# A graph layer and a routed feed-forward layer: Pool's drain at block ends, one copy of the counts, twelve last gathers, a smaller bias tile and 20 added matmuls

**Profiler page.** One profiled execution on the slowest core, in us unless ns is written; L12 is line 12 of the kernel. 1 busy time (PEld: TensorE's weight loads), 2 busy tenths in 40 slices (PEclk: granted clock), 3 DMA queues, 4 the chain that ended last, 5 costly groups with the idle time before them and its releaser, 6 DMA issues. The chain is left out here.

```text
span 3237.4 us, 56761 instructions
## 1 busy us (share of the span) xinstructions
PE 2529.6 (78%) x9025; PEld 1725.8 (53%) x9025; DVE 2112.1 (65%) x9709; ACT 1912.2 (59%) x4950; POOL 1912.8 (59%) x1951
## 2 busy tenths in 40 slices
PE   6937777777777777777777677775895999999997
PEld 5724444434344434434444343442684888888886
DVE  6766666666666666666666666674794666666665
ACT  3646566566666566566566566675883555555554
POOL 4077777777777777777777777777272222222222
PEclk8967666677766677677666767777656999999999
DMA  6666666566666666666555555544484212222210
GB/s 196 198 191 172 171 171 171 162 181 171 171 168 171 168 171 171 172 171 175 150 158 158 157 158 159 159 123 119 144 270 115 61 49 52 71 59 69 73 32 15
DMA packets 439742, 459.05 MB, mean 142 GB/s; under 512 B 88524, under 2 KB 370179, under 8 KB 439487
## 3 DMA queue, kind: packets, MB, share of 16 engines
q0 software_dynamic: 109776, 244.14, 27.8%
q1 hardware_dynamic: 302731, 186.22, 20.2%
q10 hardware_dynamic: 26980, 26.23, 2.6%
HBM read 388.31 MB, written 76.38 MB: 144 GB/s over the span
## 5 line engine op out<-in xcount | busy, mean ns | idle before, releaser
L619 POOL DMA_INDIRECT gathered<-node_rows,chunk_src x1616 | 1546.7, 957 | 492.3 <-issue 440.8
L1019 PE MATMUL sums<-gathered,onehot 128*128 128x257 f32 x3328 | 1439.0, 563 | 455.7 <-DVE node_sums L870 205.3
L1019 PEld LDWEIGHTS sums<-gathered,onehot 128*128 128x128 f32 x3328 | 779.4, 268 | 930.4 <-issue 397.1
L949 ACT ACTIVATE onehot<-dist,prob,neg_prob 128x128 f32<-128x128 f32 x1664 | 805.8, 484 | 508.2 <-PE sums L1019 501.6
L870 DVE TENSOR_TENSOR node_sums<-sums,node_sums 128x257 f32 x1560 | 648.7, 416 | 71.1 <-DVE node_sums L870 33.9
L938 ACT ACTIVATE dist<-iota,neg_pos 128x128 f32<-128x128 f32 x1664 | 643.8, 387 | 8.2 <-issue 8.1
L1753 POOL DMA_INDIRECT out<-slot_out,slot_rows x128 | 182.7, 1428 | 595.8 <-DVE slot_out L1683 363.9
L718 DVE CUSTOM_DVE_ANT_0 edge_rows<-edge_rows,we_attn 128x128 f32<-128x128 f32 x1568 | 433.2, 281 | 6.6 <-DMA edge_rows<-in_edge_attr 6.6
L1630 DVE TENSOR_TENSOR h_low<-h_raw,h_high 128x492 fp32r<-128x492 f32 x256 | 169.9, 669 | 262.6 <-ACT h_high L1592 262.4
L867 DVE SCALAR_TENSOR_TENSOR node_sums<-node_sums,factor,sums 128x257 f32 x104 | 50.2, 483 | 414.4 <-PE sums L1019 231.0
L1589 ACT ACTIVATE h_raw<-exp_psH,b1s 128x492 f32<-128x492 f32 x256 | 174.0, 680 | 102.5 <-PE exp_psH L1524 92.7
(11 more groups left out here) (230 smaller groups left out, 3132.3 us busy)
## 6 DMA issues: line engine op xcount, KB each, us to landing
edge_rows<-in_edge_attr SPq DMA_DIRECT2D x195, 512.0 KB
gathered<-node_rows,chunk_src POOLq DMA_INDIRECT x1616
w_raw<-in_L_ffn_w SPq DMA_DIRECT2D x16, 1024.0 KB, 9.4
expert_rows<-zeros SPq DMA_DIRECT2D x64, 249.8 KB
slot_rows<-expert_rows SPq DMA_DIRECT2D x31, 499.7 KB
node_rows<-node_row ACTq DMA_DIRECT2D x13, 903.0 KB, 7.9
node_x<-in_x ACTq DMA_DIRECT2D x13, 896.0 KB, 7.0
out<-slot_row SPq DMA_DIRECT2D x13, 896.0 KB, 5.2
```

Of the source, the lines that this page charges most:

```text
L619: pool.indirect_dma_start(rows[i][:, g, 0:W], None, D["table"][:, :], bass.IndirectOffsetOnAxis(of(g), 0)).then_inc(gathered[i], 16)
L949: nc.scalar.activation(onehot[:, g % RING, :], dist[:, g % RING, :], ACT.Relu, scale=neg_prob[i][:, g:g + 1], bias=prob[i][:, g:g + 1]).th ...
L1019: nc.tensor.matmul(sums[g % RING][:, 0:S], onehot[:, g % RING, :], rows[i][:, g, 0:S], start=True, stop=True).then_inc(step_summed, 1)
```

**Old kernel.**

| | before |
|---|---|
| measured, median of 3 | 3239.71 us |
| the profiled execution's own time | 3239.16 us |
| its span | 3237.4 us |
| TensorE's mean granted clock | 0.769 of full |
| busy: PE, DVE, ACT, POOL | 78%, 65%, 59%, 59% |
| edges, first gather to last sum | 168.4 to 2296.6 us |
| routing | 2296.9 to 2457 us |
| experts | 2466.2 to 3237.4 us |
| granted clock, 2320 to 2340 us and 2450 to 2470 us | 0.50 |
| granted clock, 2480 to 2540 us | 1.00 |

**Task.**

```python
# x: 12500 x 256, 200000 edges sorted by dst, edge_attr: 200000 x 128
h  = layernorm(x) @ Wn.T + bn                     # graph layer
e  = edge_attr @ We.T + be
a  = leaky_relu(sum((h[src] + e) * attn, -1), 0.01)
a  = exp(a - segment_max(a, dst)[dst])
a  = a / (segment_sum(a, dst)[dst] + 1e-16)
x  = x + relu(segment_sum(h[src] * a, dst))
t  = layernorm(x)                                 # routed layer, 8 experts
p  = softmax(t @ gate_w + gate_b)
idx, prb = argmax(p), max(p)
pos = (cumsum(one_hot(idx)) * one_hot(idx)).sum(-1) - 1
buf[idx, pos] = t                                 # where pos < 1954, the capacity
y  = relu(buf @ w1 + b1) @ w2 + b2                # w1: 256 x 1024, w2: 1024 x 256 per expert
x  = x + nan_to_num(y[idx, pos] * prb)            # 0 for tokens over the capacity
```

**Change tried.** Five things. The gate bias lies once in each partition (128 x 8) instead of 14 times, and Vector's addition reads it broadcast over the group. The last chunk of edges holds 12 real steps; Pool gathers these alone, and the four padding steps read the last real row. All four blocks end without a drain of Pool. The counts that one group hands to the next went by two copies over a tile `carry`; one copy from the running sums remains, and for the first group none. At the start of the experts TensorE runs 20 matmuls of 492 columns whose results nobody reads.

```diff
+        assert 0 < self.steps - (self.chunks - 1) * CHUNK_STEPS <= CHUNK_STEPS
...
-        block = ctx.enter_context(nc.Block())
+        block = ctx.enter_context(nc.Block(no_gpsimd_drain=True))      # in all four blocks
...
+                    real = z.steps - c * G if isinstance(c, int) and c == C - 1 else G
-                    for g in range(G):
+                    for g in range(real):
...
-            sp.dma_start(T["gate_b"][:], gate_b.rearrange("(a b e) -> a b e", a=1, b=1).to_broadcast([P, 2 * z.turn, z.experts]))\
+            sp.dma_start(T["gate_b"][:], gate_b.rearrange("(a e) -> a e", a=1).to_broadcast([P, z.experts]))\
...
-                    v.wait_ge(gathered[i], 16 * G * (n + 1))
+                    ends_here = isinstance(c, int) and c == C - 1
+                    real = z.steps - c * G if ends_here else G
+                    v.wait_ge(gathered[i], 16 * G * n + 16 * real)
...
-                    nc.vector.tensor_tensor(raw[:], rows[i][:, :, W - 1], aligned[:], ALU.add).then_inc(raw_ready, 1)
+                    op = nc.vector.tensor_tensor(raw[:, 0:real], rows[i][:, 0:real, W - 1], aligned[:, 0:real], ALU.add)
+                    if real < G:
+                        op = nc.vector.tensor_tensor(raw[:, real:G], rows[i][:, real - 1:real, W - 1].to_broadcast([P, G - real]),
+                                                     aligned[:, real:G], ALU.add)
+                    op.then_inc(raw_ready, 1)
...
-                nc.tensor.matmul(sums[g % RING][:, 0:S], onehot[:, g % RING, :], rows[i][:, g, 0:S],
+                at = min(g, z.steps - c * G - 1) if isinstance(c, int) and c == C - 1 else g
+                nc.tensor.matmul(sums[g % RING][:, 0:S], onehot[:, g % RING, :], rows[i][:, at, 0:S],
...
-                nc.vector.tensor_tensor(lg, lg, gb[:, 0:k, :], ALU.add).then_inc(lg_ready, 1)
+                nc.vector.tensor_tensor(lg, lg, gb[:].unsqueeze(1).to_broadcast([P, k, E]), ALU.add).then_inc(lg_ready, 1)
...
-                nc.vector.tensor_copy(hot[:, :, 0], carry[:])
+                if b > 0:
+                    before = sizes[b - 1]
+                    nc.vector.tensor_copy(hot[:, :, 0], hots(before)[1][:, :, before])
...
-                link(nc.vector.tensor_copy(carry[:], cum[:, :, k]))
...
-            link(nc.vector.memset(carry[:], 0.0))
+            link(nc.vector.memset(hots(sizes[0])[0][:, :, 0], 0.0))
...
+            for n in range(WARM):                                      # WARM = 20
+                nc.tensor.matmul(psH[n % HR][:, 0:z.block], F["w1_high"][:, 0, 0:P].bitcast(F32R),
+                                 F["w1_low"][:, 0, 0:z.block].bitcast(F32R), start=True, stop=True)
             turn_rows(0, 0, 0, True)
```

More of the change, by code:

```diff
@@ L603, in edges @@
         no_max = sb("no_max", [1, 1])
-        block = ctx.enter_context(nc.Block())
+        block = ctx.enter_context(nc.Block(no_gpsimd_drain=True))
         @block.gpsimd
@@ L1088, in route @@
         hot_all, cum_all = (sb(n, [P, E * (2 * U + 1)], BF16) for n in ("hot", "hot_sums"))
-        carry = sb("carry", [P, E])
         picked, place, over, slot_f = sb("picked", [P, E, 2 * U]), sb("place", [P, 2 * U]), sb("over", [P, 2 * U]), sb("slot_f", [P, 2 * U])
@@ L1381, in experts @@
     E, NB, K1, K2, TB, PR = z.experts, z.blocks, z.k1, z.k2, 4, z.slot_tile
-    HR, RAW, M, R = 4, 3, 2, z.slot_row
+    HR, RAW, M, R, WARM = 4, 3, 2, z.slot_row, 20
     WEIGHT, MEAN, RSTD, ID = range(z.dim, R)
@@ L1802, in gnn_moe @@
                     "gate_w": right("gate_weights", [P, z.k1, z.experts]),
-                    "gate_b": right("gate_bias", [P, 2 * z.turn, z.experts]),
+                    "gate_b": right("gate_bias", [P, z.experts]),
                 }
```

**Outcome.** Change in run time: -0.79%.

The changed kernel took 3212.91 us (median of 6 runs, 3208.97 to 3217.68) against 3238.32 us before (6 runs, 3236.01 to 3240.38): ratio 0.9921, 95% interval 0.9908 to 0.9934, or 25.4 us less. The forecast was 3231.0 us with 3226.5 to 3235.0 as its range. The profiled execution after took 3217.68 us (span 3215.9 us), the slowest of its six, so that the two traces (spans 3237.4 and 3215.9 us) account for 21.5 us.

What follows compares the result with a forecast made beforehand. Four stages run one after the other, with changes acting at seams or beside stages, and Pool pacing the routing. Drain 7.0 + matmuls 1.5 + copies 0.3 = 8.8 us saved, giving 3231.0 us, between 3226.5 and 3235.0.

Steps and rivals of the forecast that it cites:

- The four gathers and the bias transfer end while Pool waits, and are worth nothing: Behind the edge stage: both changes end within Pool's 29.0 us wait, so they save nothing.
- Pool's 29.0 us of idle time: At the seam behind the edge stage: Pool's wait, taken to hide its drain, the gathers and the bias transfer.
- 6.96 us of the gap behind routing are Pool's drain: Between routing and experts: 10.99 us gap, 4.03 us issue and landing, the other 6.96 us drain, which the change removes.
- no drain is in them: At the kernel's end: the 4.03 us from last scatter to span end seem to be issue and landing only.
- the drain behind the edge stage pays nothing: At the seam behind the edge stage: Pool had waited 29.0 us, so its drain there was hidden.
- The 20 matmuls win 1.5 us through the clock: Start of the experts: first product about 0.4 us late, some ten products save 0.19 us each, net gain 1.5 us.
- the 4.1 us forecast: Start of the experts: PE's clock rises about 4.1 us behind the first matmul, as soon under the added stream.
- it would stay up: Start of the experts: after the added matmuls raise the clock, transposes begin 1.0 us late but run at full clock.
- The copies are worth 0.3 us, since Pool paces the routing: In routing: copies cost Vector 0.2 to 0.6 us per group, but only the first group helps, 0.3 us.

**Why the prediction was wrong.**

The kernel became 25.4 us faster, and 8.8 were forecast. The main cause of the miss is the edge stage, where the forecast had the bias transfer and the four gathers as worth nothing. With these two parts alone the kernel took 3226.23 us against 3237.98, 11.8 us less, nearly half of the whole; the drains of Pool, which the forecast had about right, gave another 8.8 us.

**"The four gathers and the bias transfer end while Pool waits, and are worth nothing": this step failed.** The forecast looked at Pool's 29.0 us of idle time behind its last gather and took everything ahead of it as hidden. But the transfer of the gate bias, 1792 pieces that all read the same 32 bytes, took 21.1 us to land; for 14 us the DMA engines moved 7 GB/s, the gathers that Pool had issued did not land, and Vector, which needs them for the scores of the third last chunk, waited 22.37 us. The last two chunks then took 15.4 and 14.1 us instead of 20, since their gathers had long been issued, and gave part of it back. The small bias tile alone took 3232.61 us, 5.4 us less. Pool's idle time was no slack for what comes ahead of it: it was the length of the work that follows the last gather, plus the rest of this delay (29.90 us from the last gather's start before, 24.82 us with the small tile).

Pool paces the edge stage, a gather each 1.25 us, so that the last gather sets the end once nothing holds it up. Four fewer should then give 5.0 us, and with the small tile they gave 6.4 us (3232.61 to 3226.23; the 1.4 us more are no more than the scatter of the runs), but without it nothing that can be told from none (ratio 0.9996, 0.9986 to 1.0005). Each of the two parts hid some of the other's worth. The traces say the same without the scatter between runs: from the scores of the fourth last chunk to routing it took 86.3 to 87.1 us in three kernels with the old transfer and 16 gathers, 85.7 with 12 gathers alone, 82.1 with the small tile alone, 74.6 with both, and 75.8 us in the changed kernel.

**That it is where the pieces are read, and not their count,** is shown by a kernel with the small tile and an added load of 1792 pieces of 32 bytes from different addresses: that load landed in 5.8 us and the kernel took 3230.7 us. Nor was the old transfer given to a single DMA engine: its 16 completions, one of each engine, all come between 2243.05 and 2246.23 us. All engines together moved only some 106 of its pieces in a microsecond (1060 small packets in 10 us), against about 1100 in a microsecond for the pieces from different addresses (2196 in 2 us). The Trainium skill, "DMA: Bandwidth & Descriptors", section "Queues, rings and completion order", says that queues of different issuers share the same 16 DMA engines, and that each engine takes turns between the queues. The sharing agrees with gathers of Pool that wait behind a transfer of SP; by turns alone they should have gone on, and here only 6 of 1066 packets in 10 us were of 512 bytes or more. Why such reads are so slow, and whether it takes the very same 32 bytes or only a narrow stretch of memory, no run here shows.

**"6.96 us of the gap behind routing are Pool's drain": the cause was right, the size a little low.** With the drains alone left out the gap from routing's last scatter to the experts' first instruction fell from 11.02 us (the forecast had read 10.99) to 2.93 us, by 8.1 us. The forecast took the issue and landing of a scatter from the kernel's end as 4.0 us, and held that no drain is in them; without drains it was 3.3 us there, so 0.7 us were one, and at the seam 2.9 were enough. That the drain behind the edge stage pays nothing was right: nothing shows there.

**What no step had: a pause of TensorE at the loop's head.** The kernel without drains took 3224.79 us, 13.4 us less (9 to 20 by its interval), more than the seam shows. Its trace lacks a pause of 3.2 us that TensorE had at the head of the experts' loop, waiting for no other engine. The pause is in the five profiled kernels that leave TensorE's instructions as they were (56757 to 56762 instructions on all engines), and in none of the three that add some (no drains, 56773; 20 short matmuls, 56801; the whole change, 56793), where a queue of instruction loads (q8) also has 45 packets instead of 46. In the kernel before, a load of that queue runs inside the pause (it starts at 2847.5, the pause lasts from 2847.0 to 2850.2). This points to where the code lies, and not to what the new instructions do; it is argued from eight traces, and no kernel was made to move the code alone. The Trainium skill, "Runtime: NRT & Kernel Launch", section "Instruction fetch mechanics", states that a branch to code outside the window at hand stalls until it is fetched. The pause with a load inside it agrees; why three kernels take the same branch without a pause stays open.

**"The 20 matmuls win 1.5 us through the clock": the size was off.** The clock rose 3.2 us behind the first of them, sooner than the 4.1 us forecast. The step that failed is that it would stay up: after TensorE had waited 2.16 us for the first inputs it fell to half again, 0.3 us behind the start of the first product, and eight products ran at half speed where ten had. The first product came 0.2 us later in relation to Vector's first instruction. From the experts' first instruction to their last scatter, without the pause, it took 763.9 us before (767.1 less 3.2), 763.4 to 764.3 us in five other kernels without added matmuls, and 763.6 us in the changed kernel: about 0.3 us, which is no more than these differ.

**"The copies are worth 0.3 us, since Pool paces the routing": not settled.** Routing took 158.32 us before and 156.94 after; in the six other kernels that keep both copies it took between 157.2 and 158.2 us. So 0.2 to 1.4 us, within which the forecast 0.3 may be right, and no run tried the copies alone.

Together: 11.8 us from the bias transfer and the gathers, 8.1 and 0.7 from the drains, about 3 from the pause, under 1.4 from the copies and about 0.3 from the clock make some 25, and 25.4 were measured. The parts of the edge stage and the drains were run alone, the rest is read from traces.

**What to carry to other kernels.**

Idle time behind an engine's last instruction is no slack if what follows is the work that its last result starts; look at who waits for that result and for how long. Before a small transfer is called free, read its landing time and what the DMA engines move meanwhile: a broadcast that reads a few bytes over and over held nearly every other transfer up for 14 us here, longer than the loading of a megabyte of weights took (median 9.4 us). When two delays lie behind each other, take each away alone and both together, since either may hide the other.

**What was not expected of the hardware.**

- 1792 reads of the same 32 bytes took 21.1 us to land (20.8 to 22.4 us in three other kernels) and left all transfers together at 7 GB/s; 128 reads of them took 4.7 to 5.2 us, 1792 reads of different addresses 5.8 us.
- A block end with Pool's drain cost 8.1 us behind scatters that had just landed, 0.7 us at the end of the kernel, and nothing that shows where Pool had been idle for over 20 us.
- A pause of 2.6 to 3.2 us of TensorE at a loop's head came and went with a dozen to 40 instructions more in a program of some 56800.
- TensorE's clock, raised by unread matmuls, was lost again after a wait of 2.16 us, as the second product began.
